# Four small moves in a fused deformable-convolution and expert kernel: first normalised group earlier, late residual sums moved, bank order changed, last two second layers back to back

## The diff under test

On TensorE only three of the four input parts are done first; the conv part of group 0 then goes ahead of the fourth input part, and the idle products (matmuls without a use) shrink from seven to one. The layer-norm reciprocals of groups 10 and 13 move ahead of the next statistics, and ScalarE norms before it takes the next root. Of GpSimd's four late sums one stays ahead of the softmax and three go between the `h2l` subtractions of the first tile. The banks of the third and fourth spreads change places, with ScalarE copying both ahead of `second_hi(1)`. In the last tile the second layers of experts 6 and 7 run back to back; ScalarE instead of VectorE makes the last high half, VectorE instead of GpSimd the low half of expert 6.

```diff
-WB = 5, 2, 6, 7
+WB = 5, 2, 7, 6
...
+X2_EARLY = (0,)
+X2_LATE = {1: (1,), 3: (2,), 5: (3,)}
...
-            for n in range(IN_PARTS):
+            for n in X2_EARLY:
                 residual_in(n)
...
-            with pool.Fori(0, NG - 1) as t:
+            for e in range(E):
+                second_lo(e, e)
+                for n in X2_LATE.get(e, ()):
+                    residual_in(n)
+            with pool.Fori(1, NG - 1) as t:
                 for e in range(E):
                     second_lo(t * E + e, e)
-            for e in range(E - 1):
+            for e in range(E - 2):
                 second_lo((NG - 1) * E + e, e)
...
-            for n in range(IN_PARTS):
+            for n in range(IN_PARTS - 1):
                 residual_part(n)
-            pe.wait_ge(bn_agg, 1)
-            idle_work(BANK_C, 3)
             for n in range(NG):
                 if n < IN_PARTS:
                     conv_part(n)
-                    idle_work(6, 1)
+                    if n == 0:
+                        residual_part(IN_PARTS - 1)
+                    if n == IN_PARTS - 1:
+                        idle_work(6, 1)
...
-            def out_layer(s, e, par, last_one=False):
-                if last_one:
-                    pe.wait_ge(h2_last, 1)
+            def out_layer(s, e, par, last=0):
+                if last:
+                    pe.wait_ge(h2_last, last)
...
-                    second_layer(s, e, first)
+                    if not final or e < E - 1:
+                        second_layer(s, e, first)
+                    if final and e == E - 2:
+                        second_layer(s + 1, e + 1)
...
-                        out_layer(t * E + e, e, par, last_one=(e == E - 1))
+                        out_layer(t * E + e, e, par, last=e - (E - 2) + 1)
...
             for n in range(NG, 2 * NG):
+                if n in LN_ACT:
+                    ln_recip(n)
                 if n + 1 < 2 * NG:
                     ln_stats(n + 1)
-                ln_recip(n)
+                if n not in LN_ACT:
+                    ln_recip(n)
                 ln_norm(n)
...
-            last_e = E - 1
-            dve.wait_ge(h2_st, NG * E)
-            nc.vector.tensor_copy(h2h[:, last_e % 4, :], h2f[:, last_e % 4, :]).then_inc(h2_own, 1)
-            dve.wait_ge(h2_own, 1)
-            nc.vector.tensor_tensor(h2l[:, last_e % 4, :], h2f[:, last_e % 4, :], f32(h2h[:, last_e % 4, :]),
-                                    ALU.subtract).then_inc(h2_last, 1)
+            for e in (E - 2, E - 1):
+                dve.wait_ge(h2_hi, (NG - 1) * E + e + 1)
+                nc.vector.tensor_tensor(h2l[:, e % 4, :], h2f[:, e % 4, :], f32(h2h[:, e % 4, :]), ALU.subtract).then_inc(h2_last, 1)
...
+                ln_norm(NG + n)
                 if n + 1 < NG:
                     ln_root(NG + n + 1, 1)
-                ln_norm(NG + n)
...
             weights_out(2)
+            weights_out(3)
             second_hi(1, 1)
-            weights_out(3)
...
-            for e in range(E - 1):
+            for e in range(E):
                 if e + AHEAD < E:
                     first_hi((NG - 1) * E + e + AHEAD, e + AHEAD)
                 second_hi((NG - 1) * E + e, e)
```

More of the change, by code:

```diff
@@ L280, in build @@
             sem(n) for n in ("sm_v", "sm_in", "sm_exp", "w3_hi", "w3_done", "wt_done", "wt_act", "wt_dve", "wb_spread", "wb_act", "wb_dve"))
-        z1_done, h1_hi, h1_split, z2_done, h2_st, h2_hi, h2_done, h2_own, h2_last, yo_done, res_done, stored = (
-            sem(n) for n in ("z1_done", "h1_hi", "h1_split", "z2_done", "h2_st", "h2_hi", "h2_done", "h2_own", "h2_last", "yo_done",
+        z1_done, h1_hi, h1_split, z2_done, h2_st, h2_hi, h2_done, h2_last, yo_done, res_done, stored = (
+            sem(n) for n in ("z1_done", "h1_hi", "h1_split", "z2_done", "h2_st", "h2_hi", "h2_done", "h2_last", "yo_done",
                              "res_done", "stored"))
```

## What the kernel has to compute

```python
x = x + conv_ref(ln_c(x))        # offsets by a 3x3 conv, 9 bilinear samples, 1x1 sums, batch norm, relu
t = to_tokens(x)                 # 4 x 1024 tokens of 128 channels
t = t + ffn_ref(ln_t(t))         # ln_t: layer norm over the channels of a token
x = from_tokens(t, x)

def ffn_ref(x):
    feat = mean(x, axis=0)                        # over the 4 images
    w = softmax(feat @ Wr + br)                   # 1024 tokens x 8 experts
    h = relu(bn1(einsum('bfd,edh->bfeh', x, W1) + b1))
    h = relu(bn2(einsum('bfeh,ehk->bfek', h, W2) + b2))
    y = einsum('bfeh,ehd->bfed', h, Wo) + bo
    return einsum('bfed,fe->bfd', y, w)
```

## Baseline

| what | us |
|---|---|
| TensorE busy | 419.0 (97% of the span) |
| VectorE, ScalarE, GpSimd busy | 313.2, 262.0, 278.9 |
| share of the chain that ended last that is TensorE | 88% |
| first four conv groups normalised on ScalarE, from 261.81 | 2.93 for the four |
| VectorE takes the statistics of the first token group, from | 265.76 |
| the last tokens `th` written by ScalarE, from | 282.51 |
| one residual sum on GpSimd, from 286.75 | 1.28 |
| the last additions into the result on VectorE, from | 429.87 |

### Profiler output for the unedited kernel

One profiled execution on the slowest core, in us unless ns is written; L12 is line 12 of the kernel. 1 busy time (PEld: TensorE's weight loads), 2 busy tenths in 40 slices (PEclk: granted clock), 3 DMA queues, 4 the chain that ended last, 5 costly groups with the idle time before them and its releaser, 6 DMA issues.

```text
span 433.1 us, 7955 instructions
## 1 busy us (share of the span) xinstructions
PE 419.0 (97%) x2862; PEld 367.4 (85%) x2862; DVE 313.2 (72%) x635; ACT 262.0 (60%) x482; POOL 278.9 (64%) x177
## 2 busy tenths in 40 slices
PE   5999999999999999999999999788999999999996
PEld 5774999999999999999999999556888888888884
DVE  3783887879879687797777656976766766666665
ACT  2374667776666676665866545966555555555552
POOL 3553777988768857787576606754566666666663
PEclk9999999999999999999999999999999999999999
DMA  7800000000000000000000032000000000000001
GB/s 236 237 2 2 1 2 2 1 2 2 0 2 2 2 1 2 2 2 0 2 0 2 2 107 90 1 2 0 2 24 0 26 24 0 24 24 0 24 1 48
DMA packets 8229, 9.74 MB, mean 22 GB/s; under 512 B 1516, under 2 KB 5612, under 8 KB 8196
## 3 DMA queue, kind: packets, MB, share of 16 engines
q1 hardware_dynamic: 8196, 9.29, 6.7%
HBM read 7.19 MB, written 2.10 MB: 21 GB/s over the span
## 4 chain that ended last, share of the span: by engine, by line
PE 88%; DVE 3%; POOL 2%; ACT 2%; issue 1%; DMA 1%; SPq 1%; POOLq 0%; DVEq 0%
PE bank L639 23%; PE bank L616 14%; PE bank L477 14%; PE bank L479 14%; PE bank L478 14%; PE bank L521 4%; PE bank L494 1%; PE bank L504 1%; DMA xs<-in_x 1%; PE bank L564 1%; POOL xs L448 1%; PE bank L799 1%; POOL conv L436 1%; DVE xh L901 0%; PE bank L777 0%
## 5 line engine op out<-in xcount | busy, mean ns | idle before, releaser
L295 POOL TENSOR_TENSOR s_p<-hat 128x2048 f32<-128x2048 f32 x36 | 131.6, 3656 | 62.4 <-PE bank L616 55.1
L463 POOL TENSOR_TENSOR h2l<-h2f,h2h 128x512 fp32r<-128x512 f32 x63 | 81.9, 1300 | 57.9 <-ACT h2h L1380 57.8
L1027 DVE TENSOR_TENSOR s_ql<-bank,s_qh 128x512 fp32r<-128x512 f32 x144 | 97.7, 688 | 23.9 <-ACT s_qh L1330 23.7
L1330 ACT CAST s_qh<-bank 128x512 fp32r<-128x512 f32 x144 | 84.4, 587 | 16.6 <-PE bank L616 16.5
L639 PE MATMUL bank<-s_qh,yh 128*128 128x256 f32 x288 | 92.7, 322 | 0.1
L616 PE MATMUL bank<-ident,s_p 128*128 128x128 f32 x576 | 86.0, 272 | 0.4 <-DVE s_ql L1027 0.4
L639 PE MATMUL bank<-s_ql,yh 128*128 128x256 f32 x288 | 81.1, 282 | 0.0
L639 PE MATMUL bank<-s_qh,yl 128*128 128x256 f32 x288 | 80.8, 280 | 0.0
L1272 ACT CAST yh<-bank 128x384 fp32r<-128x384 f32 x96 | 46.0, 480 | 54.2 <-PE bank L479 53.9
L1177 DVE SCALAR_TENSOR_TENSOR h2f<-bank,nrm,wbc 128x512 f32<-128x512 f32 x64 | 47.9, 750 | 38.5 <-PE bank L479 36.5
L1003 DVE TENSOR_TENSOR yl<-bank,yh 128x384 fp32r<-128x384 f32 x96 | 53.2, 556 | 29.1 <-ACT yh L1272 28.5
(11 more groups left out here) (168 smaller groups left out, 720.5 us busy)
## 6 DMA issues: line engine op xcount, KB each, us to landing
xs<-in_x SPq DMA_DIRECT2D x8, 256.0 KB, 5.2
xs<-in_x SPq DMA_DIRECT2D x4, 512.0 KB, 4.4
out<-xs SPq DMA_DIRECT2D x7, 256.0 KB, 2.0
wconv_s<-in_w_conv SPq DMA_DIRECT2D x1, 576.0 KB, 5.9
conv<-in_w SPq DMA_DIRECT2D x1, 512.0 KB, 6.7
conv<-in_w2t SPq DMA_DIRECT2D x1, 512.0 KB, 8.0
conv<-in_wo SPq DMA_DIRECT2D x1, 512.0 KB, 8.6
out<-xs SPq DMA_DIRECT2D x2, 128.0 KB, 1.9
```

The source lines that it names most:

```text
L295: return eng.tensor_tensor(s_p[:, u % 2, bands, :, :], h[:, :, 0:WIN].unsqueeze(3).to_broadcast([P, n, WIN, W]), h[:, :, WIN:HAT].unsqueez ...
L463: nc.gpsimd.tensor_tensor(h2l[:, e % 4, :], h2f[:, e % 4, :], f32(h2h[:, e % 4, :]), ALU.subtract).then_inc(h2_done, 1)
L1027: nc.vector.tensor_tensor(s_ql[:, u % 2, part], bank[n % 3][:, :], f32(s_qh[:, u % 2, part]), ALU.subtract).then_inc(sq_lo, 1)
L1330: nc.scalar.copy(s_qh[:, u % 2, g * GROUP:(g + 1) * GROUP], bank[(4 * u + g) % 3][:, :]).then_inc(sq_hi, 1)
```

## Measured

The kernel now needs 0.81% less time.

The changed kernel took 431.7 us (median of 5 runs, 431.4 to 433.04) against 436.17 us: the ratio of the two is 0.9919 with a 95% interval of 0.9901 to 0.9937. The profiled execution took 431.4 us, its span 429.5 against 433.1. Part of the distance between the two medians is the clock: executions whose mean granted TensorE clock was about 0.996 took some 1.5 us more than those at 0.998 to 1.0, in both kernels, and the median of before is at the height of the former, that of after of the latter. Both traces compared here have a mean clock of 1.000, and the 3.6 us between their spans is what has to be explained.

What follows compares the result with a forecast made beforehand. TensorE was taken to bound the whole, the change acting where it waits or does useless products. Terms 1.5 (norm) + 0.95 (softmax) + 0.7 (spreads) + 1.0 (end) = 4.15 us gave 432.0 us, range 430.2 to 434.4.

Steps and rivals of the forecast that it cites:

- The first conv part 1.5 us earlier: Second layer norm: conv part starts some 1.5 us sooner, VectorE follows group upon group; 1.5 us taken for the stage.
- The reciprocals: Second layer norm: earlier reciprocals and norms of two groups may add a little; nothing counted.
- The softmax's subtraction: Softmax: subtraction of the maximum takes 1.18 us beside a GpSimd residual sum, 0.22 later; about 0.95 us comes off.
- The sums fit into GpSimd's gaps in the first tile: First tile: the three moved residual sums should fit into GpSimd's gaps.
- The feared stretching of VectorE: First tile: each moved sum delays `h2l` by 1.28, stretches a VectorE operation by 0.96; 438.7 us, chance of slower 0.04.
- The spreads: First tile: third copy frees the bank, ending a 1.1 us wait; output bias must await the fourth; 0.7 us taken.
- The end: Last expert: VectorE's 0.88 cast leaves the chain, second layer no longer behind an output layer, GpSimd frees expert 6; 1.0 us.

## Afterwards

### Why the prediction was right, and where its terms were off

The forecast was 432.0 us, the measured median 431.7. The main cause of the outcome is four separate shortenings of the one path that runs through TensorE, VectorE and ScalarE from the batch norm to the end; at equal clock they add to 3.6 us. Putting single parts back cost 1.02 us (TensorE's old order and idle products), 0.35 (the later reciprocals), 0.96 (the residual sums beside the softmax), 0.37 (the old order of the copies) and 0.39 (the second layers apart). These add to 3.09. The rest was not run alone and is known by difference only: 0.27 for the bank order and 0.26 for the engines at the end.

The sum of the forecast was 4.15 us, half a microsecond too much. That 432.0 still came within 0.3 us is partly luck of the baseline. It was subtracted from 436.17, which is where executions of the kernel before with a mean TensorE clock of 0.996 lie (435.98 to 437.16). Like with like, the kernel before has a median of 434.97 (6 runs at 0.999 to 1.0) and the changed one 431.42 (3 runs), 3.5 us apart; at 0.996 they are 436.45 (7 runs) and 432.9 (2 runs), 3.6 apart.

- **The first conv part 1.5 us earlier, "so I take 1.5 for the stage".** The start moved by 1.62, and the stage gave 1.37, but not in the way that the step had it. VectorE did not keep the first group's lead: the second group's conv part stands behind the fourth input part, VectorE waited 0.48 us for it, and the lead fell to 1.04. With the fourth input part put back in front but the idle products left out, the kernel lost only 0.34 us of it. So the new order is the smaller part; leaving out six of seven matmuls without a use made 0.68, with the old order already back.
- **The reciprocals, for which nothing was counted.** They gave 0.35 us: with them back behind the next statistics, the last tokens came 0.34 later and TensorE waited for ScalarE's norm again, 1.0 and 0.6 us. TensorE's waits for that norm, 1.6 us in all, were the longest of the kernel before in this part, and the forecast took no account of them. The gain made up for more than half of the 0.6 that the first step lost.
- **The softmax's subtraction, 0.95 us.** Right: it fell from 1.18 to 0.23, and with the sums back beside it, it took 1.18 and the kernel 0.96 more. The cause is shown: the subtraction reads two tiles of SBUF while GpSimd's sum reads SBUF, and it ended 0.09 us after that sum both in the kernel before (286.75 + 1.28 = 288.03, then 288.12) and with the sums put back (286.83, then 286.92). That it waits and does not run slower is seen earlier in the kernel before, where a VectorE addition of two SBUF tiles, 0.29 us alone, took 0.47 when it began 0.31 before the end of a GpSimd operation and 1.37 when it began 0.12 after the start of one; each time it ended 0.15 to 0.16 after GpSimd. The Trainium skill says this in "SBUF — State Buffer", section "Who interferes with whom": a VectorE instruction with two SBUF inputs contends with a GpSimd instruction that reads SBUF, and the second to issue waits for the first to finish. The trace agrees, with these numbers.
- **The sums fit into GpSimd's gaps in the first tile.** Right: their going back gained nothing later on. The feared stretching of VectorE did not come: its operations there read one operand from PSUM, and `h1l` and the scaled product took about 0.68 and 0.74 us with and without a sum beside them.
- **The spreads, 0.7 us.** Measured 0.64. The wait of 1.08 for the fourth copy went as forecast, a gain of 1.01 at the fifth spread; some 0.35 of it was given back around two waits right behind it, 0.24 for the fourth copy and 0.21 for GpSimd's first `h2l`, the second of which the forecast did not see. With the copies alone in the old order the kernel lost 0.37 us, so the bank order is not the whole of the step.
- **The end, 1.0 us.** Measured 0.65; of the four stages this one lies furthest from its forecast. Moving the second layer forward gained 0.39 us rather than the length of an output layer (0.7), because its weight load then waited 0.48 us for VectorE's low half of the first layer, which in the kernel before had been ready 0.56 ahead of its use. The change of engines gave about 0.26 by difference, and that is the cast: it did not leave the last chain, it only takes 0.62 us on ScalarE instead of 0.88 on VectorE. Freeing expert 6 from GpSimd gained nothing to be seen: its output layer waited 0.42 us for GpSimd's low half in the kernel before and 0.41 for VectorE's with the second layers apart.

### What to carry to other kernels

A head start of one group is worth what the second group can keep: read where the next engine waits for the following item, not only when the first begins. When a stage's order is changed, count what stands on the queue without a use; here leaving out idle products was worth twice the new order (0.68 us against 0.34). A VectorE operation of 0.2 us that reads two SBUF tiles can cost 1.2 on a serial chain when GpSimd streams from SBUF; beside work that VectorE does with one operand from PSUM the same streams cost nothing here.

### What was not expected of the hardware

In two of the six traced experiments, TensorE's granted clock fell to half (1.2 GHz of 2.4) near 261.3 us in one and 261.1 in the other and came back in the microsecond after 264, though TensorE was busy without a gap throughout. What it did before was the same as in the others: for 2.1 us from about 258.4, 16 bias products that are two columns wide and a few more narrow ones, then products of 128 columns. Four input parts took 5.45 instead of 3.82 us in the one, three took 4.55 instead of 2.92 in the other, and all after them came 1.6 us later. All traced executions without it had mean clocks of 1.000; the two with it had 0.996, and of 13 further runs of the kernel before 7 show 0.996 as well, of the 5 of the changed kernel 2. That those fell at the same place is likely from the equal cost of about 1.5 us, but they were not traced. The idle products stand behind this stretch: the clock fell in the experiment that had them back as well as in one without them, and in the changed kernel's trace it stayed full without six of them. Whether wider or fewer bias products would keep it was not tried.
